# A two-layer graph network: the destination one-hot built by ScalarE in two activations instead of by VectorE's compare

## What was changed

In both edge phases VectorE's compare of `dst_b` with the partition's window column is taken out. ScalarE computes the absolute difference into a new f32 tile `far` (the column, now kept negated, is the bias), and then `hot_t` = relu(1 - far). A new semaphore orders the two. In phase 0 ScalarE's slots now begin at -2, as VectorE's do.

```diff
--- before.py
+++ after.py
@@ -640,6 +640,8 @@
         win = sb("win", [K3, FEED, 2 * H0], BF16)
         hot = sb("hot", [P, HOTS, QUAD, WIN])
         hot_t = sb("hot_t", [K3, PAR, GE], BF16)
+        far = sb("far", [K3, PAR, GE])
+        far_done = sem("far_done")
         msg = sb("msg", [P, PAR, QUAD, ACC0])
         sc_a = sb("sc_a", [P, PAR, QUAD, H0])
         sc_b = sb("sc_b", [P, PAR, QUAD, H0])
@@ -745,9 +747,19 @@
                                    ACT.Copy).then_inc(own_in, 1)
 
                 def slot(k, it, p, base, rounds, has):
-                    act.wait_ge(score_done, base + (k + PAR + 1))
-                    act.wait_ge(sum_done, base + (k - PAR + HOTS + 1))
-                    act.activation(msg[:, k % PAR, :, D:ACC0], sc_c[:, k % PAR, :, :], ACT.Exp).then_inc(exp_done, 1)
+                    if has(0):
+                        act.wait_ge(score_done, base + (k + PAR + 1))
+                        act.wait_ge(sum_done, base + (k - PAR + HOTS + 1))
+                        act.activation(msg[:, k % PAR, :, D:ACC0], sc_c[:, k % PAR, :, :], ACT.Exp).then_inc(exp_done, 1)
+                    if has(2):
+                        n = k + 2
+                        if k == -2:
+                            act.wait_ge(pass_set, p * 2 + 2)
+                        act.wait_ge(dst_in[n % FEED], (rounds * (RING // FEED) + (n // FEED + 1)) * 32)
+                        act.wait_ge(dst_done, base + (n - PAR + FEED + 1))
+                        act.activation(far[:, n % PAR, :], dst_b[:, n % FEED, :], ACT.Abs, bias=s.wcol_now[0:K3, 0:1]).then_inc(far_done, 1)
+                        act.wait_ge(far_done, base + (n + 1))
+                        act.activation(hot_t[:, n % PAR, :], far[:, n % PAR, :], ACT.Relu, scale=-1.0, bias=1.0).then_inc(hot_t_done, 1)
 
                 def node(k, w, at, wi):
                     if k in (3, 4):
@@ -788,7 +800,7 @@
                 act.sem_inc(normed, 1)
                 act.sem_inc(x1_copied, 1)
                 act.sem_inc(q_copied, 1)
-                turns(act, z, s, 0, 0, slot, node, passed)
+                turns(act, z, s, -2, 0, slot, node, passed)
 
             @block.tensor
             def _(pe):
@@ -854,7 +866,7 @@
                 dve.sem_inc(acc_done, PAR)
                 dve.sem_inc(score_done, PAR)
                 dve.tensor_copy(s.iota_now[:, :], s.iota[:, :]).then_inc(pass_set, 1)
-                dve.tensor_copy(s.wcol_now[:, :], s.wcol[:, :]).then_inc(pass_set, 1)
+                dve.tensor_scalar(s.wcol_now[:, :], s.wcol[:, :], -1.0, None, ALU.mult).then_inc(pass_set, 1)
 
                 dve.tensor_copy(ad_c[:, :, 0:H0], a_dst).then_inc(prep, 1)
                 dve.tensor_tensor(sum_b[:, :, :], s.bound[:, :, :], a_dst, ALU.add).then_inc(prep, 1)
@@ -898,10 +910,6 @@
                         n = k + 2
                         if k == -2:
                             dve.wait_ge(pass_set, p * 2 + 2)
-                        dve.wait_ge(dst_in[n % FEED], (rounds * (RING // FEED) + (n // FEED + 1)) * 32)
-                        dve.wait_ge(dst_done, base + (n - PAR + FEED + 1))
-                        dve.tensor_tensor(hot_t[:, n % PAR, :], dst_b[:, n % FEED, :], s.wcol_now[0:K3, 0:1].to_broadcast([K3, GE]),
-                                          ALU.is_equal).then_inc(hot_t_done, 1)
                         dve.wait_ge(sum_done, base + (n + 1))
                         dve.tensor_tensor(hot[:, n % HOTS, :, :], across(s.iota_now[:, :], QUAD),
                                           over(s.rel[:, bass.ds(it * RING + n, 1), :].rearrange("p o j -> p (o j)"), WIN),
@@ -973,7 +981,7 @@
                 def passed(p, at, wi):
                     dve.wait_ge(acc_done, at + PAR)
                     dve.tensor_scalar(s.iota_now[:, :], s.iota_now[:, :], float(WIN), None, ALU.add).then_inc(pass_set, 1)
-                    dve.tensor_scalar(s.wcol_now[:, :], s.wcol_now[:, :], float(WIN), None, ALU.add).then_inc(pass_set, 1)
+                    dve.tensor_scalar(s.wcol_now[:, :], s.wcol_now[:, :], -float(WIN), None, ALU.add).then_inc(pass_set, 1)
                 dve.sem_inc(v1_done, 1)
                 turns(dve, z, s, -2, 1, slot, node, passed)
                 dve.wait_ge(pass_set, 4)
```

## The computation

```python
# layer 0 (4 heads of 24)
h = (x @ W).reshape(N, H, D)
e = leaky_relu(a_src[src] + a_dst[dst], 0.2)
m = segment_max(e, dst, N)
e = exp(e - m[dst])
alpha = e / segment_sum(e, dst, N)[dst]
out = segment_sum(alpha[:, :, None] * h[src], dst, N) + gat_bias
x = layernorm(x + layernorm(x + out @ proj_W.T + proj_b) * ln_g + ln_b)
# layer 1 (8 heads of 12)
K, Q, V = x @ Wk + bk, x @ Wq + bq, x @ Wv + bv      # by heads
score = K[src] * Q[dst] / sqrt(D) * (edge_attr @ We + be)
score = exp(clip(score.sum(-1, keepdims=True), -5, 5))
out = segment_sum(V[src] * score, dst, N) / (segment_sum(score, dst, N) + 1e-6)
x = layernorm(x + out)
```

## The kernel as it stood

| what | value |
|---|---|
| time, median of 3 runs | 2253.78 us (2250.95 to 2259.64) |
| profiled execution, its own time | 2246.52 us |
| its span | 2244.6 us |
| TensorE (PE) busy | 1502.4 us, 67% |
| VectorE (DVE) busy | 1415.2 us, 63%, 4271 instructions |
| ScalarE (ACT) busy | 512.3 us, 23%, 1183 instructions |
| GpSimd (POOL) busy | 1652.6 us, 74%, 1675 instructions |
| mean granted TensorE clock | 0.51 |
| chain that ended last | POOL 36%, issue 11%, all others under 1% each |

### Its profile

How to read it: one execution, slowest core, us unless ns; L and a number is a source line. 1 busy time by engine, 2 the same in 40 slices (tenths; PEclk the granted TensorE clock), 3 DMA queues, 4 the chain that set the end, 5 groups by cost and what they waited for, 6 DMA issues and landing times. The chain is left out here.

```text
span 2244.6 us, 36119 instructions
## 1 busy us (share of the span) xinstructions
PE 1502.4 (67%) x8119; PEld 1313.6 (59%) x8119; DVE 1415.2 (63%) x4271; ACT 512.3 (23%) x1183; POOL 1652.6 (74%) x1675
## 2 busy tenths in 40 slices
PE   4434444444444444444459999999999999999997
PEld 3433333333333333333348888888788788888886
DVE  4455565555555555555546776776777777777766
ACT  2212132222222221221311222222222222222222
POOL 2777777777777777777737777777777777777775
PEclk8555555555555555555555555555555555555555
DMA  5433333333333333333335555555555555555553
GB/s 126 78 65 75 74 72 78 73 72 78 72 70 78 71 73 76 73 76 73 65 101 145 145 143 149 140 144 148 144 142 145 143 148 146 144 146 145 140 149 83
DMA packets 231213, 241.81 MB, mean 108 GB/s; under 512 B 98234, under 2 KB 203994, under 8 KB 231162
## 3 DMA queue, kind: packets, MB, share of 16 engines
q0 software_dynamic: 66560, 126.20, 24.9%
q1 hardware_dynamic: 153544, 103.21, 18.1%
q10 hardware_dynamic: 11057, 11.87, 1.6%
HBM read 227.15 MB, written 13.96 MB: 107 GB/s over the span
## 5 line engine op out<-in xcount | busy, mean ns | idle before, releaser
L1041 POOL DMA_INDIRECT got<-T,idx x832 | 821.1, 987 | 280.9 <-issue 280.9
L711 POOL DMA_INDIRECT got<-T,idx x832 | 823.2, 989 | 275.7 <-issue 275.7
L821 PE MATMUL ps_acc<-hot,msg 128*100 128x40 f32 x1664 | 323.6, 370 | 594.8 <-DVE msg L911 594.8
L821 PEld LDWEIGHTS ps_acc<-hot,msg 128*100 128x100 f32 x1664 | 293.0, 282 | 613.6 <-DVE msg L911 613.6
L1128 PE MATMUL ps_e<-w_e,attr_t 97*128 97x96 f32 x1664 | 414.2, 431 | 17.2 <-DVE prod_e L1175 12.4
L1128 PEld LDWEIGHTS ps_e<-w_e,attr_t 97*128 97x128 f32 x1664 | 374.0, 330 | 39.9 <-issue 39.2
L1137 PE MATMUL ps_acc<-hot,msg 128*104 128x40 f32 x1664 | 326.2, 372 | 11.9 <-DVE msg L1197 4.7
L1137 PEld LDWEIGHTS ps_acc<-hot,msg 128*104 128x104 f32 x1664 | 307.3, 290 | 42.4 <-DVE msg L1197 41.9
L889 DVE TENSOR_TENSOR sc_a<-got,ps_dst 128x16 f32<-128x16 f32 x208 | 35.6, 171 | 397.4 <-DMA got<-T,idx 392.5
L1171 DVE TENSOR_TENSOR prod<-got,ps_dst 128x384 f32<-128x384 f32 x208 | 115.1, 553 | 250.9 <-DMA got<-T,idx 250.1
L1114 PE MATMUL ps_attr<-cst,attr 128*96 128x128 f32 x832 | 222.4, 423 | 12.6 <-DMA attr<-in_edge_attr_dram 12.6
(11 more groups left out here) (158 smaller groups left out, 1610.9 us busy)
## 6 DMA issues: line engine op xcount, KB each, us to landing
dst_b<-REL SPq DMA_DIRECT2D x416, 120.0 KB
attr<-in_edge_attr_dram SPq DMA_DIRECT2D x208, 192.0 KB
got<-T,idx POOLq DMA_INDIRECT x1664, 2.7
T<-kv ACTq DMA_DIRECT2D x25, 187.5 KB
win<-QT SPq DMA_DIRECT2D x208, 22.5 KB
QT<-q_t ACTq DMA_DIRECT2D x25, 140.6 KB
win<-DT SPq DMA_DIRECT2D x208, 1.9 KB
out_dram<-y ACTq DMA_DIRECT2D x25, 93.8 KB
```

Of the source, the lines that this page charges most:

```text
L711: pool.indirect_dma_start(got[:, g % RING, j, :], None, d.T0, bass.IndirectOffsetOnAxis(ap=s.idx[:, g, j:j + 1], axis=0)).then_inc(gathere ...
L821: ins = pe.matmul(ps_acc[n % PAR][0:ACC0, 0:WIN], msg[:, n % PAR, j, :], hot[:, n % HOTS, j, :], start=(j == 0), stop=(j == QUAD - 1))
L1041: pool.indirect_dma_start(got[:, g % RING, j, :], None, d.T1, bass.IndirectOffsetOnAxis(ap=s.idx[:, g, j:j + 1], axis=0)).then_inc(gathere ...
```

## Expected

GpSimd's gathers were taken to bound both edge phases, with the added ScalarE work and saved VectorE time off its path. The sum was 2254 + 0; the forecast was 2252 us, range 2240 to 2265.

## Timing with the edit

Faster: a run takes 2.5% less time than it did.

With ScalarE building the one-hot the kernel takes 2194.68 us (2194.17 to 2197.62, 4 runs) against 2252.36 us before (2244.93 to 2259.64, 4 runs). The ratio is 0.9747, with a 95% interval of 0.9713 to 0.978: faster by 58 us, or 2.5%.

The account below looks back on a forecast made before the run.

Parts of the forecast that it names:

- the sum, 2254 + 0: Whole kernel: the change adds 0 to 2254 us, since none of it is on GpSimd's path; 0.80 within 0.5%.
- GpSimd bounds both phases: Both edge phases: GpSimd's four gathers per 512 edges take about 5.3 us per group, about 2200 of 2244.6 us.
- The compare does not slow GpSimd, since a gather that lay over a whole compare took 0.95 us: VectorE's compare against GpSimd's gathers: 0.95 us is the usual length, so removing the compare gives nothing back there.
- The saved VectorE time only lengthens its wait: VectorE, both edge phases: 690 ns saved per group, 287 us in all, only lengthens its wait for gathers.
- The one-hot comes 0.5 us later, and that is hidden: One-hot for group k+2, made beside group k's messages: wanted one slot later, so 0.5 us delay is hidden.
- ScalarE's price: ScalarE's two added passes over 512 columns: about 1.2 us per group, some 490 us in all, off GpSimd's path.
- The way to slower, two table loads per group: ScalarE: if absolute value and exponential share no table, two 1.28 us loads per group, about 2350 us; slower 0.11.

## Afterwards

### Why the prediction was wrong

The forecast was 2252 us, no change, on three legs: GpSimd's gathers set the pace, VectorE and ScalarE have slack in every group, and VectorE's compare does not slow a gather. The first two held. The third failed, and with it the sum, 2254 + 0: the kernel took 2194.68 us.

**The main cause.** VectorE's compare, with both inputs in SBUF, held up the gathers on the engine that sets the pace. A gather that reaches a point about 127 ns after its start while such an instruction runs, one that began some 50 ns or more before the gather, waits there until the instruction ends. Before the change 273 gathers met the compare this way, and all were stretched, from 944 to 1107 ns in the mean. With nothing changed but the place of the compare's second operand, PSUM instead of SBUF, the kernel took 2206.56 us against 2254.28, with the compare still on VectorE and still 684 ns long. With the compare put back into the kernel after the change, beside ScalarE's one-hot and into a scratch tile that nobody reads, the kernel took 2257.48 us with the operand in SBUF and 2211.9 us with it in PSUM. The second SBUF input is thus worth 46 to 48 of the 58 us.

**GpSimd bounds both phases: right.** 2 x 832 gathers with their gaps fill about 2200 of 2244.6 us, and the span followed the gathers: they became 53.4 us shorter, the span 48.9 us.

**"The compare does not slow GpSimd, since a gather that lay over a whole compare took 0.95 us": wrong, and the step that failed.** That gather had begun 0.18 us before the compare. It was past its 127 ns and could not show the conflict. One row was taken for all cases, and what counts is which of the two begins first. Other rows pointed the other way: the gathers' mean was 987 ns while the one read was 0.95 us, which over 1664 gathers is some 60 to 70 us without an explanation, more than the whole gain. The trace also had the other case: a gather that began 0.32 us after a compare took 1.19 us.

**Why VectorE met the gathers so often.** VectorE starts on a group when its last gather lands, 2.4 to 3.6 us after GpSimd issued it (median 2.7), so its instructions tend to fall at the same place in GpSimd's rhythm group after group: in the first phase 159 of 208 compares began 300 to 500 ns before a gather, in the second, where they are spread more widely, 62 of 208. Conflicts of this kind don't average out.

**"The saved VectorE time only lengthens its wait": nearly.** Of the 58 us, 12 to 17 come only when the compare leaves VectorE altogether (2206.6 or 2211.9 us with its second operand in PSUM, 2194.7 us without it). In the traces these are gathers too: beyond 945 ns each they take 32.5 us with the operand in PSUM, and 20.4 us after the change. The compare sets back VectorE's message, its product of the gathered values with the exponential, by 0.4 us (it starts 1.54 us after the group's first VectorE operation against 1.13 us in the first phase, 2.77 against 2.32 us in the second). At that later place the message, which has two SBUF inputs, stretches gathers by 17.5 us in all, against 2.4 us after the change; two layer-norm operations with two SBUF inputs add 6.2 us that they don't cost after it. That is read from the traces; no run moves the message alone. A last conflict got worse: where VectorE splits a window's queries in three operations with two SBUF inputs, 22 gathers lose 10.1 us after the change (one at 706.11 us took 1.41 us), against 2.0 us before.

**"The one-hot comes 0.5 us later, and that is hidden": hidden, but it is 1.0 us.** Counted from the group's first VectorE operation, the one-hot is ready after 2.40 us instead of 1.39 in the first phase, and after 3.58 instead of 2.62 in the second (medians). TensorE waited for it twice, 5.5 us in all, and the gaps between the gathers did not grow (534.4 us in all before and after).

**ScalarE's price: right in kind, low in size.** Forecast were 2 x 0.59 us per group from its copy of 512 columns. The absolute difference took 0.71 to 0.72 us and the relu 0.63 us, so 1.34 us per group; its busy time rose from 512.3 to 1022.3 us, 510 us where about 490 had been forecast (neighbouring instructions overlap by some 0.1 us, so it is less than 416 x 1.34). It is off the path, as forecast: VectorE waited for the exponential 16.7 us in all in the first phase, against 10.4.

**The way to slower, two table loads per group: did not happen.** The trace has 149 table loads before and after. The Trainium skill (ScalarE: Activation LUTs, section Table sets: the hidden batching unit) says that relu and abs are in every set, and the trace agrees.

### What to carry to other kernels

When GpSimd sets the pace, look at the spread of its instructions' lengths before calling another engine's work hidden: with a median of 944 to 946 ns and a mean of 987 to 989 something holds them up. Then sort the long ones by what VectorE was doing at their start, in both orders of start. The cure need not be another engine: one small operand moved from SBUF to PSUM, with the compare as long as before, gave 48 of the 58 us here. Nor is a shorter instruction a cure by itself: with the compare at half its length, 352 ns, the kernel took 2215.64 us, 9 us more than with the full-length compare and its operand in PSUM.

### What the runs showed of the hardware that had not been expected

- A gather issue of 944 ns is held near one point, about 127 ns from its start. After that, a whole VectorE instruction with two SBUF inputs can run beside it at no cost to either: before the change, 50 compares began 127 to 350 ns into a gather, took 677 to 694 ns, and none of the gathers was over 952 ns. What the gather reads or writes at that point no run shows.
- A few tens of ns decide which of the two waits. A compare with both inputs in SBUF that began 51 to 130 ns ahead of a gather held it in 14 of 14 cases, 41 to 50 ns ahead in 5 of 10, and less than that or behind it in none of 32; the 11 that began up to 40 ns ahead took some 740 ns instead of 690 (kernel before, and kernel after with the compare put back). VectorE's message, which multiplies the gathered values, falls mostly on that side after the change: 226 began between 29 ns ahead of a gather and 123 ns into it, one of these gathers was over 952 ns, and the messages took 599 ns in the mean against 551 over all messages before.
- The hold lasts to the end of the VectorE instruction and grows one for one with what is left of it, up to a gather of 1.47 us. Where two such instructions follow each other with no wait between them, as the first two of the three that split the queries, all 22 gathers that met the first after the change were held to the end of the second, up to 1.41 us.
- The tensor-scalar form of the same compare took 352 ns against 690, and holds gathers as the two-input form does. So does a tensor-scalar addition of a constant, 288 ns long with one SBUF input (13 of 13, before the change). A reduction with one SBUF input held none of 34.
- ScalarE's relu over the same 120 x 512 elements held none of the 87 gathers that it met in this way. Of 196 that met its absolute difference, which reads the same int16 tile as the compare did, 174 were not stretched, and the other 22 all met VectorE's message at the same time.
